# Normalisation, logits and route of two expert mixtures taken into the attention blocks ahead of them, and a rewritten second attention block

### What does this kernel compute?

```python
h = take(tok_w, x)                                     # (8, 512, 128)
h = h + attn0(layernorm(h))      # products to 256, 7-tap convolutions both ways, silu, gate, product, norm
h = h + ffn0(layernorm(h))       # 8 experts, width 512, gelu; one expert per token
h = h + attn1(layernorm(h))      # state-space block both ways: 4-tap convolution, chunked scan, gate, rms norm, fuse
h = h + ffn1(layernorm(h))       # 8 experts, width 256, relu; two experts per token
# ffn: logits = xn @ gate + b; top 1 (or 2) experts; out = sum of weight * expert(xn)
# rms norm in attn1: y = y * rsqrt(mean(y * y) + 1e-5), then y @ ssm_out.T @ fuse.T + fuse_b
```

### What does the change do?

- In both attention blocks, each finished slab's moments, normalisation, transposes and logits for the next mixture are issued inside later slabs (class `Mixture`), and so are the route and the scatter of the mixture's first group. The last one or two slabs and the second group's route are issued between the first expert tiles.
- The groups are 4 and 4 slabs in the first mixture, and 5 and 3 in the second one (47 and 31 tiles). The number of tiles stays 46 and 78.
- TensorE waits for the first mixture's expert loads (`moe0_in`) ahead of the slabs of the first attention block.
- The second attention block convolves block 0 by four products with diagonal matrices for each direction, in place of ScalarE products and GpSimd sums. Block 1 is convolved on VectorE alone. The input is scaled on ScalarE. The rms factor is applied to the output products (`finish`) and no longer to `y`. The exponential of the decays stays in PSUM.
- Loops over slabs and tiles are unrolled.

```diff
+            for t in range(MT):
+                nc.vector.tensor_scalar(k["mdiag"][:, t, :], k["ident"][:], k["mtap"][:, 0, t:t + 1], None, ALU.mult)
...
             for s in range(NSEQ):
                 if s + 1 < NSEQ:
                     conv(s + 1, 0)
+                if s >= 3:
+                    m.dve_logits(s - 3, LOGITS)
                 if s:
                     last_moments(s - 1)
+                if s == ROUTE:
+                    m.dve_first_pick(0)
+                    m.dve_count(0)
                 if s + 1 < NSEQ:
                     conv(s + 1, 1)
                 if s:
                     residual(s - 1)
+                if s == ROUTE:
+                    m.dve_starts(0, SUMS)
+                    m.dve_positions(0)
+                if s == ROUTE + 1:
+                    m.dve_tiles(0)
+                    m.dve_weights(0)
                 for g in range(HB):
                     gated(s, g)
                 if s + 3 < NSEQ:
                     first_moments(s + 3)
+                if s:
+                    m.dve_moments(s - 1)
...
+            m.pool_iota()
             gather(pool, w, k, range(EARLY * NT, NSEQ * NT))
             for s in range(NSEQ):
                 if s:
                     norm2(s - 1)
                 bias(s)
+                if s == ROUTE + 1:
+                    pool.wait_ge(k["blank"], 16)
+                    m.pool_scatter(0, rows_in, range(NT * SPLIT[0][0]))
                 if s + 3 < NSEQ:
                     norm(s + 3)
+                if s:
+                    m.pool_norm(s - 1)
...
             back_weights()
+            pe.wait_ge(k["moe0_in"], 16 * EXPERT_LOADS[0])
             for s in range(NSEQ):
                 forward(s)
                 if s + 2 < NSEQ:
...
                 if s + 2 < NSEQ:
                     products(s + 2)
+                if s >= 2:
+                    if s + 2 < NSEQ:
+                        pe.wait_ge(front_used, FRONT * (s + 2) + 3)
+                    elif s + 2 == NSEQ:
+                        pe.wait_ge(front_used, FRONT * NSEQ)
+                    m.pe_tokens(s - 2, [LOGITS[:, P * j:P * (j + 1)] for j in range(NT)])
+                if s == ROUTE:
+                    m.pe_sums(0, SUMS)
                 output(s)
+                if s >= 2:
+                    m.pe_logits(s - 2, LOGITS)
...
+                if s >= 2:
+                    m.act_scale(s - 2)
                 for g in range(HB):
                     silu(s, 1, g)
                 if s + 2 < NSEQ:
                     front(s + 2)
+                if s >= 2:
+                    m.act_tokens(s - 2, [(0, T, LOGITS[:])])
+                if s == ROUTE:
+                    m.act_exponent(0)
                 if s + 3 < NSEQ:
...
+            def shift(s):
                 dve.wait_ge(rstd_ready, s + 1)
-                for j in range(NT):
-                    tile = h[:, bass.ds(NT * s + j, 1), :].rearrange("p a d -> p (a d)")
-                    last = nc.vector.tensor_scalar(f["xn"][u][:, j, :], tile, f["mv"][:, j, 0:1],
-                                                   f["rstd"][:, j:j + 1], ALU.subtract, ALU.mult)
-                last.then_inc(xn_ready, 1)
...
-            def block1(s, u, first=False):
...
-                nc.vector.tensor_tensor(mixer[:, c], decay[c % 2][:],
+                nc.vector.tensor_tensor(mixer[:, c], SEG[c % 2][:].rearrange("p (h l) -> p h l", h=NH),
                                         cb[c % 2][:].unsqueeze(1).broadcast_to([P, NH, P]),
...
+            def finish(s):
+                dve.wait_ge(out_ready, 2 * NT * (s + 1))
+                dve.wait_ge(rr_ready, 2 * s + 2)
+                dve.wait_ge(biased, s + 1)
+                for d in range(2):
+                    for j in range(NT):
+                        c = chunk_of(d, j)
+                        ins = nc.vector.scalar_tensor_tensor(h[:, NT * s + j, :], OUT_BANK[d][:, D * j:D * (j + 1)],
+                                                             rr[:, c:c + 1], h[:, NT * s + j, :], ALU.mult, ALU.add)
+                        if d == 0:
+                            n = st.mark(ins)
+                    if d == 0:
+                        st.need(n)
+                ins.then_inc(out_used, 1)
...
-            def norm(s, half):
-                dve.wait_ge(rr_ready, 2 * s + half + 1)
-                for c in range(NT * half, NT * (half + 1)):
-                    nc.vector.tensor_scalar(yn[:, c, :], y[:, c, :], rr[:, c:c + 1], None, ALU.mult).then_inc(yn_ready, 1)
...
+                    if s and c == 1:
+                        dve.wait_ge(out_used, s)
+                        m.dve_moments(s - 1)
+                    if s == ROUTE + 1 and c == 0:
+                        m.dve_positions(0)
+                    if s == ROUTE + 1 and c == 3:
+                        m.dve_tiles(0)
+                    if s == ROUTE + 1 and c == 4:
+                        m.dve_weights(0)
+                    if most and c == 2:
                         stats(s + 2)
-                    if left == 2 and c == 5:
...
-                        norm(s, 0)
-                if left:
+                    if most and c == 4:
+                        shift(s + 2)
+                if more:
                     mix(s + 1, C - 1)
-                norm(s, 1)
-                if left == 2:
-                    block1(s + 2, u)
+                if most:
                     dt_in(s + 2)
+                    conv(s + 2, u, 1)
+                    dt_out(s + 2, u)
                     conv(s + 2, u, 2)
-                    dt_out(s + 2, u)
-                dve.wait_ge(out_ready, NT * s + NT + 2)
-                n = st.mark(nc.vector.tensor_tensor(o[:], OUT_BANK[:].rearrange("p (j d) -> p j d", d=D),
-                                                    k["fuse_b"][:].unsqueeze(1).broadcast_to([P, NT, D]), ALU.add))
-                st.need(n)
-                hs = h[:, bass.ds(NT * s, NT), :]
-                nc.vector.tensor_tensor(hs, hs, o[:], ALU.add).then_inc(out_used, 1)
-                if left == 2:
+                if s:
+                    m.dve_logits(s - 1, LOGITS)
+                if s == ROUTE:
+                    m.dve_first_pick(0)
+                    m.dve_second_pick(0)
+                    m.dve_count(0)
+                finish(s)
+                if most:
                     conv(s + 2, u, 3)
-                if left == 2:
-                    st.end()
-            slabs(dve, step)
...
-            def conv_sums(s, u, blk):
-                terms = SUMMED[blk]
-                for i, (t, d) in enumerate(terms):
-                    pool.wait_ge(prod_ready[blk], (1 + len(terms)) * s + i + 2)
-                    chain = 2 - blk
-                    if i >= chain:
-                        pool.wait_ge(conv_sum, ADDS * s + blk * len(TERMS) + i - chain + 1)
-                    to = act_x[u][:, d, blk, :]
-                    nc.gpsimd.tensor_tensor(to, prod[blk][:, 0, :] if i < chain else to, prod[blk][:, 1 + i, :],
-                                            ALU.add).then_inc(conv_sum, 1)
...
+            def bias(s):
+                pool.wait_ge(xn_ready, NT * (s + 1))
+                nc.gpsimd.tensor_tensor(h[:, NT * s:NT * (s + 1), :], h[:, NT * s:NT * (s + 1), :],
+                                        k["fuse_b"][:].unsqueeze(1).broadcast_to([P, NT, D]),
+                                        ALU.add).then_inc(biased, 1)
...
+                    if s and c == 2:
+                        m.pool_norm(s - 1)
                     if c == 5:
                         rms(s, 0)
+                    if s == ROUTE + 1 and c >= 3:
+                        m.pool_scatter(0, rows_in, range(2 * (c - 3), 2 * (c - 2)))
+                    if s == ROUTE + 2:
+                        m.pool_scatter(0, rows_in, range(22 + c, 23 + c))
...
-            slabs(pool, step)
+                if s == ROUTE + 1:
+                    m.pool_scatter(0, rows_in, range(10, 22))
+                if s >= SPLIT[0][0]:
+                    pool.wait_ge(late_added, LATE)
+                bias(s)
+            m.pool_scatter(0, rows_in, range(30, SCATTERS))
...
+            def front_conv(s, d):
+                pe.wait_ge(front_used, FRONT * s + 5 + d)
+                for t in range(MT):
+                    last = nc.tensor.matmul(FRONT_BANK[d][:], k["mdiag"][:, t, :], xbc[:, 0, span(t, d)],
+                                            start=(t == 0), stop=(t == MT - 1))
+                last.then_inc(conv0_ready, 1)
...
-                if c >= 2 or not first:
-                    act.wait_ge(mixer_ready, C * s + c - 1)
                 act.wait_ge(seg_ready, C * s + c + 1)
-                nc.scalar.activation(decay[c % 2][:].rearrange("p h l -> p (h l)"), SEG[c % 2][:],
-                                     ACT.Exp).then_inc(decay_ready, 1)
+                nc.scalar.activation(SEG[c % 2][:], SEG[c % 2][:], ACT.Exp).then_inc(decay_ready, 1)
...
+            def scale(s, u):
```

(151 more changed lines are left out.)

843 lines of the change are left out of this document (416 added, 427 removed).

### What does the profiler show before the change?

How to read it: one execution, slowest core, us unless ns; L and a number is a source line. 1 busy time by engine, 2 the same in 40 slices (tenths; PEclk the granted TensorE clock), 3 DMA queues, 4 the chain that set the end, 5 groups by cost and what they waited for, 6 DMA issues and landing times. The chain is left out here.

```text
span 1143.3 us, 16479 instructions
## 1 busy us (share of the span) xinstructions
PE 819.0 (72%) x4419; PEld 634.8 (56%) x4419; DVE 774.1 (68%) x1856; ACT 455.6 (40%) x1138; POOL 550.7 (48%) x589
## 2 busy tenths in 40 slices
PE   2599999837599546497877878687878754199920
PEld 2255455427599523275757566666666754198810
DVE  0548888566455576789898988888887566055643
ACT  2544343102366443435454445445453210077710
POOL 6442222213705185436464645555555125773775
PEclk9799999975699867679797979797978965599965
DMA  5058000000223240000000000000000000254632
GB/s 101 12 154 217 1 0 1 1 0 19 89 75 96 70 97 7 0 1 1 1 1 0 0 0 0 0 0 0 0 1 1 1 1 33 67 152 131 160 108 76
DMA packets 85282, 47.87 MB, mean 42 GB/s; under 512 B 23028, under 2 KB 80632, under 8 KB 85240
## 3 DMA queue, kind: packets, MB, share of 16 engines
q1 hardware_dynamic: 60216, 24.55, 8.5%
q0 software_dynamic: 7168, 14.69, 4.6%
q10 hardware_dynamic: 17856, 8.13, 2.4%
HBM read 25.72 MB, written 21.63 MB: 41 GB/s over the span
## 5 line engine op out<-in xcount | busy, mean ns | idle before, releaser
L1673 DVE COPY s_we<-experts 128x642 f32 (+1 forms) x124 | 76.4, 617 | 64.3 <-DVE s_ys L1681 61.3
L1843 ACT ACTIVATE s_hid<-s_bank,s_we 128x128 f32<-128x128 f32 x340 | 101.2, 366 | 43.8 <-PE s_bank L1816 40.9
L1816 PE MATMUL s_bank<-s_xt,s_we 128*128 128x128 f32 x680 | 102.3, 285 | 1.5 <-issue 0.5
L1805 PE MATMUL s_bank<-s_we,s_hid 128*128 128x128 f32 x680 | 98.9, 279 | 0.6 <-ACT s_hid L1843 0.6
L673 PE MATMUL a_bank<-a_xf,a_back_w 128*128 128x512 f32 x224 | 97.5, 592 | 0.0
L1816 PEld LDWEIGHTS s_bank<-s_xt,s_we 128*128 128x128 f32 x680 | 88.8, 197 | 5.4 <-issue 3.9
L1805 PEld LDWEIGHTS s_bank<-s_we,s_hid 128*128 128x128 f32 x680 | 86.6, 193 | 2.2 <-ACT s_hid L1843 0.9
L522 DVE SCALAR_TENSOR_TENSOR a_conved<-a_xp,tap,a_conved 128x512 f32<-128x512 f32 x96 | 78.4, 819 | 12.8 <-ACT a_conved L734 9.9
L1713 POOL DMA_INDIRECT rows_in<-s_xn_all,s_pos x64 | 63.0, 984 | 37.3 <-issue 19.2
L1722 POOL DMA_INDIRECT s_back<-rows_out,s_pos x64 | 62.6, 978 | 36.9 <-issue 18.9
L1267 PE MATMUL c_bank<-c_xdt,c_mixer 128*128 128x64 f32 x512 | 72.7, 291 | 0.0
(11 more groups left out here) (247 smaller groups left out, 2111.0 us busy)
## 6 DMA issues: line engine op xcount, KB each, us to landing
s_xs<-rows_in SPq DMA_DIRECT2D x124, 64.0 KB, 2.0
rows_out<-s_ys ACTq DMA_DIRECT2D x124, 64.0 KB, 1.9
rows_in<-zeros SPq DMA_DIRECT2D x1, 4992.0 KB, 20.0
experts<-in_L_ffn_W SPq DMA_DIRECT2D x1, 2048.0 KB, 9.7
experts<-in_L_ffn_W SPq DMA_DIRECT2D x4, 512.0 KB, 6.4
out<-h SPq DMA_DIRECT2D x8, 256.0 KB, 2.4
experts<-in_L_ffn_b SPq DMA_DIRECT2D x8, 128.0 KB, 4.6
experts<-in_L_ffn_w SPq DMA_DIRECT2D x1, 1024.0 KB, 6.1
```

The source lines that it names most:

```text
L1673: nc.vector.tensor_copy(we[u][:], k[f"experts{n}"][:, bass.ds(e, 1), :].rearrange("p a c -> p (a c)")).then_inc(w_copied, 1)
L1805: last = nc.tensor.matmul(bank[4 + v % 2][:, 0:D], hid[v][:, g, :], we[v][:, W2.start + D * g:W2.start + D * (g + 1)], start=(g == 0), sto ...
L1816: last = nc.tensor.matmul(bank[2 + v % 2][:, P * g:P * (g + 1)], we[v][:, W1.start + P * g:W1.start + P * (g + 1)], xt[v][:], start=True, ...
L1843: last = nc.scalar.activation(hid[v][:, g, :], bank[2 + v % 2][:, P * g:P * (g + 1)], func, bias=we[v][:, B1.start + g:B1.start + g + 1])
```

### How long did it take before?

| what | us |
| --- | --- |
| median of 3 runs | 1146.84 (1146.27 to 1146.97) |
| the profiled execution | 1145.19 |
| span of its profile | 1143.3 |
| TensorE busy | 819.0 (72%) |
| VectorE busy | 774.1 (68%) |
| GpSimd busy | 550.7 (48%) |
| ScalarE busy | 455.6 (40%) |

### Faster or slower?

New time over old: 0.9606, so faster.

The changed kernel takes 1101.35 us, where the kernel before takes 1146.55 us in the same comparison: a ratio of 0.9606 (95% interval 0.9579 to 0.9633), 45 us faster. The forecast was 1049 us in a range of 1005 to 1090, so the direction held, but the gain is less than half of what was forecast, and the time lies outside the range.

A forecast was written before the change was run, and what follows sets the result against it. The prediction took TensorE to bound the first attention block and to become the bound in the second's slabs. It summed 1147 + 9 (first half) - 65 (second mixture's front) - 42 (second attention block) = 1049 us, range 1005 to 1090.

The forecast's parts named there:

- The stall: Ahead of the first attention block's first product: TensorE waits for expert loads, about 49 us, passed on to the block's end.
- The fronts: Ahead of the mixtures' tiles: moments, logits, route and scatter of the first group leave, -45 us and -65 us.
- ten scatters and a last normalisation behind the last slab: End of the second attention block: ten scatters left there and the last slab's norm cost about 8 us.
- moved work: First attention block: transposes and logits, some 5 us; second one: 2 us of logits per slab; second mixture's tiles unchanged.
- its way to slower: Second attention block grows by 60 us as TensorE keeps its waits and 40 scatters hold VectorE up: 1150 us; slower 0.03.
- The rewritten block: Second attention block: -3.5 us per slab, -28 in all, and -14 in the lead-in; -42 us in the sum.
- the lead-in: Second attention block, the 109 us ahead of its steady slabs: -14 us.
- The 3.5 us: Second attention block's slabs: 3.5 us less per slab, -28 in all, with TensorE becoming the bound.
- The reason given for the lead-in: Second attention block's lead-in: the chain through the GpSimd sums stood alone there, so -14 us.
- the second front: Ahead of the second mixture's tiles: 72.80 us leave, about 8 us come back for scatters and norm, -65 us.
- the first front: Ahead of the first mixture's tiles: 49.20 us leave, 4 of them are kept, -45 us.

### Why was the prediction wrong?

**The main cause of the outcome.** The kernel is 45 us faster because the fronts of both mixtures are gone: from the end of an attention block to the first expert tile it is 3.7 us in place of 51.5, and 19.1 us in place of 75.7, together 104 us. The rewritten second attention block adds 28 us in its lead-in with slab 0 and 19 us in slabs 1 to 5. Against these 151 us stand 49 us of a new stall, in which TensorE waits for the first mixture's expert weights, and 58 us by which the stretches that took in the moved work grew. Two runs test parts of this by themselves: with TensorE's wait for the expert loads moved to the end of slab 2 of the first attention block the kernel took 1052.97 us, 48.4 less than the 1101.35 of the changed kernel; with the route and the forty scatters of one group put back ahead of the second mixture's tiles it took 1124.13 us, 22.8 more (49.8 us more at that front, 28.6 us less in slabs 6 and 7 of the attention block ahead). The first mixture's front has no run of its own.

**The stall was priced right.** The prediction read from the first product at 63 us and from DMA traffic until about 112 us that TensorE would stand still for 49 us, and that a block bound by TensorE would pass this on. It stood still for 50.0 us, and 48.4 came back when the wait was moved.

**The fronts were nearly right.** Forecast were -45 and -65 us; the two stretches shrank by 47.8 and 56.6. For ten scatters and a last normalisation behind the last slab the forecast left 8 us; 19.1 us remain, 12.4 of them the ten scatters at one in 1.26 us.

**The step that failed: moved work was taken as almost free where it lands.** The prediction charged 5 us for it in the first attention block. In the second one it counted 2 us of logits per slab, and then took 3.5 us off all eight slabs, those with the route and the scatters too. For the first mixture's tiles it put nothing, and it said that those of the second and the tail keep their length. The traces measured:

- In the first attention block +14.2 us in place of +5. The transposes and logits themselves were priced right: slabs 2 to 5 take 23.3 us for 22.1, together 5.0 more. But slab 6 takes 6.6 us more (29.9 us for 23.2), as VectorE works on the route while TensorE waits 8.4 us for the gated result (3.3 before). Slab 7 adds 1.2, and slab 0 adds 1.5, whose first eight products took 5.14 us behind the stall and 3.70 us before.
- In slabs 6 and 7 of the second one +18.5 us in place of -7. With the bias ahead of the scatters in GpSimd's queue the kernel took 1090.44 us, 10.9 less: a short instruction that the chain needs, the bias added to `h`, was queued behind twelve scatters. With route and scatters taken out, these slabs took 66.8 us in place of 95.4 (before: 76.9), so the shortening was there, and the moved work ate it. The prediction had named scatters that hold VectorE up as its way to slower, at 60 us; they did hold it up, by 12.2 us, through that bias.
- In the tiles of the first mixture +10.5 us, and in the second mixture's tiles and tail +14.7 us, where nothing was forecast. In the first one, the first tile's result comes 4.7 us later after its start than before and the next ten 5.3 us later; from there a tile takes 1.9 us in both kernels. The second mixture's first group reaches the gathers 72.2 us after its first tile, for 54.8 before. Of these 17.4 us, 3.1 pass ahead of the first result, with the clock at its lower level, and 9.8 in the ten tiles behind it, where route pieces of VectorE stand between the weight copies. Eight more tiles in this group are 8.7, as 5 slabs stand in it now and not 4, and about 4 come back because a tile from the eleventh on takes 1.07 us for 1.21; no run tests which edit brings that. From there GpSimd issues 64 gathers without a pause, 80.7 us from the first to the last, so what is lost in the first group is lost at the end. Spreading the route over more tiles left the time at 1101.95 us: it is paid for wherever it stands.

**The rewritten block was right in size for the slabs, too small for the lead-in, and its reason holds in part.** Forecast were -14 us for the lead-in and -3.5 us per slab; measured were -28.1 us for the lead-in with slab 0 (forecast: -17.5), and -3.7 us on average for slabs 1 to 5. The 3.5 us had no working of their own, and they stood beside a mean slab of 53 us, which counts the short slabs 6 and 7; slabs 1 to 5 took 58.9 us. That they came out is partly luck. The reason given for the lead-in, the chain through the GpSimd sums, is borne out for most of it: with the diagonal convolution alone in the kernel before, slab 0 finished 17.2 us earlier, and the kernel took 1126.61 us. No run shows which edit brings the other 10.9 us. In the steady slabs the convolution alone brings little: slabs 1 to 4 took 58.4 us (59.1 before), since TensorE became the bound at once, as the prediction had said, and its new products ate the gain.

The rest, down to 54.7 us, came with other edits, as shorter waits of TensorE and as a higher clock; that the clock rose because the waits fell is argued and not shown: its mean granted share over four slabs was 0.85 before, 0.91 with the convolution alone, and 0.98 in the changed kernel, where TensorE is busy for 92% of the time. At 0.98 its 1154 recorded products took less (200.9 us) than 1104 at 0.91 (210.0 us). The Trainium skill, "TensorE: Matmul & The Clock Gate", section "HAM oscillation — how this bites in real kernels", tells of the loss in a kernel whose groups of products stand apart by waits for a DMA: each group starts at the lower clock. The second mixture's trace agrees in kind, where the wait is for a weight copy of VectorE, with 0.61 us for four products ahead of a gap of 2.56 us and 1.06 us behind it.

**The sum.** By the spans, the kernel gained 43.8 us where 98 were forecast. Of the 54.2 us between them, 25.5 are slabs 6 and 7, 25.2 the tiles and tails of both mixtures, 9.2 the first attention block, 8.4 the second front and 0.4 the stall; the lead-in with slab 0 gave back 10.6, the first front 2.8 and slabs 1 to 5 1.1.

### What carries over to other kernels?

Work that leaves the front of a stage is paid for in the stage that takes it in, in the queue of the engine that issues it: put it behind whatever the chain needs from that engine, and count its busy time against that engine's slack there, instruction by instruction. A wait for a load that moves to an earlier place must be looked up in the DMA traffic: one line cost as much as the whole change gained. And once TensorE is the bound, taking work from another engine brought nothing by itself (the rms factor back on `y`, 8.4 us of VectorE over four slabs, left the time at 1100.99 us); ask instead which waits of TensorE an edit takes away.

### What did the runs show of the hardware?

In the second attention block, a VectorE instruction of the convolution (128x512 elements, two SBUF inputs) took 744 to 748 ns where no sum of GpSimd's stood beside it, and up to 1760 ns beside such sums, which take 1500 ns each; with the sums of the convolution's block 0 gone, the same 401 VectorE instructions of four slabs took 184.2 us in place of 209.5. The Trainium skill, "SBUF — State Buffer", section "SBUF: two separate sides", describes an exclusive lock on a pair of ports that VectorE and GpSimd share, held for a whole instruction by whichever of the two starts first. The traces agree: where block 1's sums remain, instructions of one form take between 751 and 1636 ns.

An indirect DMA of 128 rows takes GpSimd about 0.95 us, and in a row one comes every 1.26 us, gathers and scatters alike, so 64 of them are about 81 us of GpSimd. That time, and not the bandwidth, sets the end of this kernel: from 1040 us on, with TensorE done, the DMA engines are busy for 0.31 of the time.
